# Raw expert weights all outside qT, loads issued in one run, and ScalarE makes the upper parts of three experts

## The chip, the cores and the metric

The kernel runs on all 8 cores of one Trainium2 chip. Each core works on 4 of the 32 batch elements, and nothing is exchanged between cores. The time is that of the slowest core, in microseconds on the device; the kernel before has a median of 149.12 us over 3 runs (148.98 to 160.44).

## The reference

The input x is 32 sequences of 128 rows by 128 values, with a context of the same shape. Two layers follow one another, each an attention and a feed-forward part that are added to x:

- A: layer norm, one-head attention of width 128 to the context, with the 32 largest of 128 scores of each row kept, softmax, and an output projection.
- B: layer norm, x into 64 values s, then for each of them 16 hinges relu(s * W1 + b1) weighted by W2 and summed, and a projection back to 128.
- C: layer norm (twice, the second with gamma and beta), 16-head attention of head width 64 to the context, softmax over all 128 keys, output projection, times tanh(gate).
- D: layer norm, a mixture of 8 experts. Gates are a softmax over 8 logits with the best two kept and normalised. Each expert is 128 to 512 (gelu) to 128.

```python
h = jnp.einsum('btd,edh->bteh', x, W1) + b1[None, None]
h = jax.nn.gelu(h, approximate=False)
eo = jnp.einsum('bteh,ehd->bted', h, W2) + b2[None, None]
return jnp.einsum('bte,bted->btd', g, eo)
```

## The kernel before

Everything lies in SBUF: x as 128 partitions by 4 x 128 values (J = 4 sequences, two pairs), kT and vC for part C, and the weights. Each engine has its own program, written out by hand in order, and the engines meet only at semaphores. There is no planner; what comes behind a wait on an engine waits as well.

**The experts.** Part D multiplies in 16 bits, with each 32-bit weight as the sum of two 16-bit numbers. For each expert e the weights w1 and w2 (256 KB each, 128 x 512 values) are loaded raw, multiplied by 256 in place, rounded to w1hi and w2hi, and the remainders go to w1lo and w2lo. All of this is GpSimd's `split_expert` (lines 286 to 298): four instructions with one tensor operand and two subtractions. Each split counts e_split up by one. TensorE's `layer1(e)` waits for e_split of at least e + 1. GpSimd splits expert 0 in part A, 1 and 2 after the bias of part B, 3 once xn for part C is complete (`xn_ok` of 12), then multiplies probabilities by reciprocals in part C (line 330, 16 times), and splits 4 to 7 at the end, beside part D.

**Where the raw weights lie.** qT, the queries of part C (128 x 8 x 512), is not used until C begins. Its first six blocks hold the raw weights of experts 0 to 2; experts 3 to 7 have w1raw and w2raw. So nothing may be written to qT before the splits of 0 to 2 are done. VectorE, before its first `copy_q0`, waits for e_split of 4 (`dve.wait_ge(e_split, E // 2)`), then for 3. ScalarE waits for 3 ahead of `copy_q(2)`.

**The loads.** SyncE issues every load from one queue: x, wa, ctxT, cols, rows and wk at the start. It then waits for part A's first two probabilities (a_p) and issues expert 0 and wv, waits for x_a and issues expert 1, waits for all xn of part B and issues expert 2 and wq, waits for five hinges (b_r) and issues experts 3 and 4, waits for b_g and issues experts 5 to 7, wo and b2e.

**Queries and scores of C.** x32 in two halves (pairs of sequences) is multiplied by wq in 8 blocks of 128 columns (`queries`, line 470) into two PSUM banks in turn. Block c may overwrite its bank when block c - 2 has been copied to qT. Blocks 0, 1, 6 and 7 are copied by VectorE (`copy_q0`, line 1056), blocks 2 to 5 by ScalarE (`copy_q`, line 802). TensorE's order is: blocks 0 and 1, the turning of the second half of xn, blocks 2 to 5, `scores(0)` (16 matmuls of line 501), blocks 6 and 7, the second half's queries (line 480), with `scores(1)` between. scores(0) waits for the copies of blocks 0 to 3. VectorE's row maxima (line 1037) follow each scores, then ScalarE's exponentials (line 810), VectorE's reciprocals and GpSimd's products.

**ScalarE around it.** In part B and the start of C it copies the key and value products with `copy_fill(f)` (line 699) and transposed x with `copy_x` (703) and `copy_x_c` (783), makes ten hinges (779), and loads the Exp table (688) as the last thing before `copy_q(2)`. `fill(f)` on TensorE needs copy_fill(f - 2) to be done.

Of the kernel before, what the change touches and what calls it, by code (L numbers as in the profile page):

```python
# [21 lines left out]
ALU = mybir.AluOpType  # L22
ACT = mybir.ActivationFunctionType
# [3 lines left out]
P = 128  # L27
B = 32
J = B // CORES
# [4 lines left out]
JP = J // 2  # L34
# [4 lines left out]
PE_H = INNER - DVE_H  # L39
UNITS = 2 * J  # L40
E, HID = 8, 512
# [3 lines left out]
W1SCALE = 256  # L45
W2SCALE = 256
# [32 lines left out]
def build(nc, t, out):  # L79
    with ExitStack() as ctx:  # L80
        def sb(name, shape, dt=F32):
            return ctx.enter_context(nc.sbuf_tensor(name, shape, dt))
# [4 lines left out]
        def blk(a, j, n=1):  # L87
# [11 lines left out]
        wv = sb("wv_sb", [P, CH * P])  # L99
        wo = sb("wo_sb", [P, CH, P])  # L100
        qT = sb("qT", [P, CH, N])
        IN_QT = 3
        w1raw = sb("w1raw", [P, E - IN_QT, HID])
        w2raw = sb("w2raw", [P, E - IN_QT, HID])
        raw = [(qT[:, e, :], qT[:, e + IN_QT, :]) if e < IN_QT else (w1raw[:, e - IN_QT, :], w2raw[:, e - IN_QT, :])
               for e in range(E)]
        ident = blk(wa, A_ID)

        stats = sb("stats", [P, J, 6])
# [46 lines left out]
        w1hi = sb("w1hi", [P, E, HID], F16)  # L156
        w1lo = sb("w1lo", [P, E, HID], F16)
        w2hi = sb("w2hi", [P, E, HID], F16)
        w2lo = sb("w2lo", [P, E, HID], F16)
# [27 lines left out]
        def pair(a, p):  # L187
# [16 lines left out]
        ld_e = [sem(f"ld_e{e}") for e in range(E)]  # L204
# [4 lines left out]
        var_ok, std_ok, xn_ok, turned, xT_ok = map(sem, ("var_ok", "std_ok", "xn_ok", "turned", "xT_ok"))  # L209
# [3 lines left out]
        a_max, a_neg, a_exp, a_p, a_t, a_tc, a_o, x_a = map(sem, ("a_max", "a_neg", "a_exp", "a_p", "a_t", "a_tc", "a_o", "x_a"))  # L213
# [5 lines left out]
        c_s, c_max, c_exp, c_rec, c_norm, c_t, c_tc, c_pv, c_o, c_out, bias_c, x_c = map(sem, (  # L219
            "c_s", "c_max", "c_exp", "c_rec", "c_norm", "c_t", "c_tc", "c_pv", "c_o", "c_out", "bias_c", "x_c"))  # L220

        e_split, d_hi, d_lo, d_x32, d_lg, d_lgs, d_gap, d_tanh, d_gate, d_gt, d_gtc, d_b2, d_b2a = map(sem, (
            "e_split", "d_hi", "d_lo", "d_x32", "d_lg", "d_lgs", "d_gap", "d_tanh", "d_gate", "d_gt", "d_gtc", "d_b2",
            "d_b2a"))
        d_l1, d_g, d_hhi, d_hlo, d_l2, d_comb = map(sem, ("d_l1", "d_g", "d_hhi", "d_hlo", "d_l2", "d_comb"))

# [1 line left out]

            return blk(bank(L1[0] if s == STEPS - 1 and i else L2[s % 2]), i)

        E_A, E_B, E_C = 1, IN_QT, IN_QT + 1
        NF = CH + 2 * J
        NORM_D = 3

# [3 lines left out]
        @block.sync  # L238
        def _(sp):
            sp.dma_start(x[:, :], t["x"]).then_inc(ld_x, 16)  # L240
            sp.dma_start(wa[:, :], t["wa"]).then_inc(ld_wa, 16)
            sp.dma_start(ctxT[:, :], t["ctxT"]).then_inc(ld_ctx, 16)
            sp.dma_start(cols[:, :], t["cols"]).then_inc(ld_cols, 16)
            sp.dma_start(rows[:, :], t["rows"]).then_inc(ld_rows, 16)
            sp.dma_start(wk[:, :], t["wk"]).then_inc(ld_wk, 16)

            def load_expert(e):
                sp.dma_start(raw[e][0], t["w1"][e]).then_inc(ld_e[e], 16)
                sp.dma_start(raw[e][1], t["w2"][e]).then_inc(ld_e[e], 16)

            sp.wait_ge(a_p, JP)
            load_expert(0)
            sp.dma_start(wv[:, :], t["wv"]).then_inc(ld_wv, 16)
            sp.wait_ge(x_a, JP)
            load_expert(1)
            sp.wait_ge(xn_ok, 2 * J)
            load_expert(2)
            sp.dma_start(wq[:, :], t["wq"]).then_inc(ld_wq, 16)
            sp.wait_ge(b_r, PE_H // 2)
            load_expert(3)  # L260
            load_expert(4)
            sp.wait_ge(b_g, 1)
            for e in range(5, E):
                load_expert(e)
            sp.dma_start(wo[:, :, :], t["wo"]).then_inc(ld_wo, 16)
            sp.dma_start(b2e[:, :], t["b2e"]).then_inc(ld_b2e, 16)
            for j in range(J):

                sp.wait_ge(d_comb, JP * (E * (j // JP) + E - 1) + j % JP + 1)
                sp.dma_start(out[:, P * j:P * (j + 1)], blk(acc, j)).then_inc(stored, 16)  # L270
            sp.wait_ge(stored, 16 * J)


        @block.gpsimd
        def _(pool):
            own = Own(pool, pool_own)
            pool.memset(eps[:, 0:1], LN_EPS)
            pool.memset(eps[:, 1:2], LN_EPS * LN_EPS).then_inc(eps_ok, 1)
            pool.wait_ge(ld_wa, 16)
            pool.wait_ge(ld_cols, 16)  # L280
            pool.tensor_tensor(diag[:, :, :], ident.unsqueeze(1).to_broadcast([P, PE_H, P]),
                               cols[:, C_W2:C_W2 + PE_H].unsqueeze(2).to_broadcast([P, PE_H, P]),
                               ALU.mult).then_inc(b_diag, 1)


            def split_expert(e):
                w1, w2 = raw[e]
                pool.wait_ge(ld_e[e], 32)
                one = own.did(pool.tensor_scalar(w1, w1, float(W1SCALE), 0.0, ALU.mult, ALU.add))
                two = own.did(pool.tensor_scalar(w2, w2, float(W2SCALE), 0.0, ALU.mult, ALU.add))  # L290
                own.after(one)
                three = own.did(pool.tensor_scalar(w1hi[:, e, :], w1, 1.0, 0.0, ALU.mult, ALU.add))
                own.after(two)
                four = own.did(pool.tensor_scalar(w2hi[:, e, :], w2, 1.0, 0.0, ALU.mult, ALU.add))
                own.after(three)
                pool.tensor_tensor(w1lo[:, e, :], w1, w1hi[:, e, :], ALU.subtract)
                own.after(four)
                pool.tensor_tensor(w2lo[:, e, :], w2, w2hi[:, e, :], ALU.subtract).then_inc(e_split, 1)

            def add_bias(bias, normed, mark):  # L300

                pool.wait_ge(xn_ok, normed)
                xv = x[:, :].rearrange("p (j d) -> p j d", j=J)
                pool.tensor_tensor(xv, xv, bias.unsqueeze(1).to_broadcast([P, J, P]), ALU.add).then_inc(mark, 1)

            pool.wait_ge(ld_rows, 16)
            pool.wait_ge(a_wvo, 1)
            own.did(pool.tensor_tensor(boA[:, :], blk(wvo, 1), blk(rows, R_BO), ALU.add))
            own.after()
            add_bias(boA[:, :], J, bias_a)  # L310
            for e in range(E_A):
                split_expert(e)

            add_bias(blk(rows, R_BOUT), 2 * J, bias_b)
            for e in range(E_A, E_B):
                split_expert(e)
            pool.wait_ge(tg_ok, 1)
            own.did(pool.tensor_scalar(boC[:, :], blk(rows, R_BC), tgate[:, 0:1], 0.0, ALU.mult, ALU.add))

            pool.wait_ge(xn_ok, 3 * J)  # L320
            for e in range(E_B, E_C):
                split_expert(e)
            for u in range(2 * UNITS):
                if u == 4:
                    own.after()
                    add_bias(boC[:, :], 3 * J, bias_c)

                pool.wait_ge(c_rec, u + 1)
                pv = pr[:, u % 4, :].rearrange("p (a n) -> p a n", n=P)
                pool.tensor_tensor(pv, pv, prec[:, u % 4, :].unsqueeze(2).to_broadcast([P, 4, P]),  # L330
                                   ALU.mult).then_inc(c_norm, 1)
            for e in range(E_C, E):
                split_expert(e)


# [349 lines left out]
        def _(act):  # L685
            def table(func):

                act.activation(scrap[:, 0:1], eps[:, 0:1], func)
# [7 lines left out]
            def copy_fill(f):  # L696
                act.wait_ge(f_mm, f + 1)
                dst = kT[:, f, :] if f < CH else vC[:, f - CH, :]
                act.activation(dst, bank(FILL[f % 2]), ACT.Copy).then_inc(f_copy, 1)

            def copy_x(n, p):
                act.wait_ge(turned, J * n + JP * (p + 1))
                act.activation(pair(x32, p), bank(TURN[p])[:, 0:HALF], ACT.Copy).then_inc(xT_ok, 1)

            act.wait_ge(eps_ok, 1)
            table(ACT.Sqrt)
            deviation(0, 0, 0)
# [60 lines left out]
            copy_fill(8)  # L768
            copy_fill(9)
            copy_x(1, 0)  # L770
            copy_fill(10)
            copy_x(1, 1)
            act.wait_ge(b_s, 2)
            act.wait_ge(b_c1, 1)
            for h in range(PE_H):
# [5 lines left out]
            def copy_x_c(p):  # L781
                act.wait_ge(turned, 2 * J + JP * (p + 1))
                act.activation(pair(x32, p), bank(TURN[p])[:, 0:HALF], ACT.Identity, scale=cols[:, C_GAMMA:C_GAMMA + 1],
                               bias=cols[:, C_BETA:C_BETA + 1]).then_inc(xT_ok, 1)

            copy_fill(11)
            copy_fill(12)
            deviation(2, 0, 1, 1.0 + LN_EPS)
# [3 lines left out]
            deviation(2, 1, 1, 1.0 + LN_EPS)  # L792
            copy_fill(15)
            table(ACT.Exp)


            def copy_q(c):
                if c == 2:

                    act.wait_ge(e_split, IN_QT)  # L800
                act.wait_ge(q_mm, c + 1)
                act.activation(qT[:, c, 0:HALF], bank(FILL[c % 2])[:, 0:HALF], ACT.Copy, scale=-SCALE_C).then_inc(q_copy, 1)

# [48 lines left out]
            for s in range(STEPS):  # L852
# [3 lines left out]
                for c in range(HC):  # L856
                    k = HC * (s % E) + c
# [23 lines left out]
        def _(dve):  # L881
# [221 lines left out]
                    next(steps, None)  # L1103


            dve.wait_ge(e_split, E // 2)
            dve.wait_ge(e_split, IN_QT)
            copy_q0(0)
            copy_q0(1)
            maxima(0)  # L1110
# [215 lines left out]
```

## Time and profile before

| | us |
|---|---|
| median of 3 runs | 149.12 |
| the profiled execution | 149.53 |
| its span (core 6, the slowest) | 147.8 |
| spans of the 8 cores | 144.4 to 147.8 |
| TensorE busy, core 6 | 125.9 (85%) |
| VectorE busy | 104.4 (71%) |
| ScalarE busy | 102.0 (69%) |
| GpSimd busy | 65.8 (45%) |

The span runs from the first to the last instruction of a core. The busy times are of instructions, and matmuls overlap in them. The granted clock is the share of full TensorE speed that the chip allowed.

### The profile page before, as it was taken

What the parts mean: (1) busy time and instruction counts of PE and PEld (TensorE: products, weight loads), DVE (VectorE), ACT (ScalarE), POOL (GpSimd) and SP (SyncE); (2) the same over time, 40 slices, a digit from 0 to 9 for tenths busy, and PEclk for the clock granted to TensorE, in tenths of its full rate; (3) what the DMA queues carried; (4) which work ended last, traced back from release to release, by engine and by line L of the source; (5) the groups of instructions that cost most, each with busy time, mean ns of one, the idle gap of its engine ahead of it and who ended that gap; (6) DMA issues with size and microseconds to landing.
All of it is one profiled execution on the core that took longest, in us unless ns stands there. A gap on an engine that the chain in (4) does not pass through costs nothing.

```text
span 147.8 us, 3217 instructions; the slowest of 8 cores (144.4 to 147.8 us)
## 1 busy us (share of the span) xinstructions
PE 125.9 (85%) x1136; PEld 97.1 (66%) x1136; DVE 104.4 (71%) x308; ACT 102.0 (69%) x290; POOL 65.8 (45%) x76
## 2 busy tenths in 40 slices
PE   0199989979942999999999779997949999999993
PEld 0067444456322668778878668986838899989993
DVE  0776995495722059955777998599999997776584
ACT  4147997594660548478877478899771898997960
POOL 0060419699365005763543348999998000000000
PEclk9999999999997589999999999999995999999999
DMA  4940295267992000000000000000000000100001
GB/s 107 238 150 0 42 232 154 59 232 209 234 328 82 0 0 0 0 7 0 7 2 0 0 4 0 0 4 0 0 0 4 2 0 4 36 4 2 0 4 36
DMA packets 4208, 8.07 MB, mean 55 GB/s; under 512 B 600, under 2 KB 1120, under 8 KB 4192
## 3 DMA queue, kind: packets, MB, share of 16 engines
q1 hardware_dynamic: 4192, 7.86, 18.9%
q8 instruction: 9, 0.15, 0.4%
q14 instruction: 7, 0.06, 0.1%
HBM read 7.60 MB, written 0.26 MB: 53 GB/s over the span
## 4 chain that ended last, share of the span: by engine, by line
PE 54%; DVE 18%; ACT 12%; issue 5%; DMA 4%; POOL 4%; SPq 1%; DVEq 0%
ACT pr L810 5%; PE ps L591 4%; PE ps L593 4%; PE ps L592 4%; DMA ctxT_sb<-ctxT 4%; PE ps L501 4%; PE ps L547 4%; PE ps L548 3%; PE ps L549 3%; PE ps L443 3%; PE ps L470 3%; PE ps L362 3%; PE ps L542 3%; DVE kT L1182 3%; PE ps L480 3%
## 5 line engine op out<-in xcount | busy, mean ns | idle before, releaser
L810 ACT ACTIVATE pr<-ps,nmax 128x128 f32<-128x128 f32 x64 | 22.7, 378 | 10.6 <-DVE nmax L1037 10.6
L330 POOL TENSOR_TENSOR pr<-pr,prec 128x512 f32<-128x512 f32 x16 | 16.7, 1042 | 26.0 <-DVE prec L1045 25.9
L859 ACT ACTIVATE kT<-ps,cols_sb 128x256 f32<-128x256 f32 x44 | 17.5, 475 | 5.8 <-PE ps L549 5.5
L591 PE MATMUL ps<-w2hi,kT 128*128 128x128 f16 x88 | 16.0, 224 | 3.1 <-DVE vA L1198 2.1
L547 PE MATMUL ps<-xhi,w1hi 128*128 128x256 f16 x64 | 17.9, 279 | 0.0
L548 PE MATMUL ps<-xlo,w1hi 128*128 128x256 f16 x64 | 17.9, 279 | 0.0
L549 PE MATMUL ps<-xhi,w1lo 128*128 128x256 f16 x64 | 17.7, 277 | 0.0
L593 PE MATMUL ps<-w2hi,kT 128*128 128x128 f16 x88 | 16.1, 225 | 0.0
L592 PE MATMUL ps<-w2lo,kT 128*128 128x128 f16 x88 | 16.1, 225 | 0.0
L1182 DVE TENSOR_TENSOR kT<-kT 128x1024 f16<-128x1024 f32 x10 | 12.7, 1269 | 4.0 <-ACT kT L873 3.9
L1037 DVE TENSOR_REDUCE nmax<-ps 128x4 f32<-128x512 f32 x16 | 10.6, 680 | 6.2 <-PE ps L501 6.2
L810 ACT ACTIVATION_READ_ACCUMULATOR pr<-ps,nmax 128x1 f32 x64 | 13.9, 216 | 0.0
L873 ACT ACTIVATE kT<-kT 128x1024 f16<-128x1024 f32 x11 | 11.6, 1054 | 0.9 <-ACT kT L859 0.4
L512 PE MATMUL ps<-wa_sb,pr 128*128 128x128 f32 x64 | 10.3, 283 | 2.3 <-POOL pr L330 2.3
L591 PEld LDWEIGHTS ps<-w2hi,kT 128*128 128x128 f16 x88 | 8.9, 101 | 4.2 <-ACT vC L873 2.3
L1052 DVE COPY pts<-ps 128x512 f32<-128x512 f32 x16 | 10.8, 678 | 0.4 <-PE ps L512 0.3
L470 PE MATMUL ps<-x,wq_sb 128*128 128x256 f32 x16 | 6.5, 548 | 4.6 <-DVE qT L1056 4.6
L501 PE MATMUL ps<-kT,qT 64*128 64x128 f32 x128 | 10.2, 304 | 0.0
L512 PEld LDWEIGHTS ps<-wa_sb,pr 128*128 128x128 f32 x64 | 6.9, 140 | 4.7 <-POOL pr L330 3.8
L501 PEld LDWEIGHTS ps<-kT,qT 64*128 64x128 f32 x128 | 8.6, 204 | 2.2 <-issue 2.2
L343 PE MATMUL ps<-wa_sb,xn 128*128 128x128 f32 x16 | 4.0, 329 | 6.4 <-DMA wa_sb<-wa 6.2
L1198 DVE SCALAR_TENSOR_TENSOR vA<-ps,gw,vA 128x128 f32<-128x128 f32 x28 | 8.5, 343 | 0.7 <-PE ps L593 0.7
(151 smaller groups left out, 347.4 us busy)
## 6 DMA issues: line engine op xcount, KB each, us to landing
qT<-w SPq DMA_DIRECT2D x6, 256.0 KB, 3.1
w1raw<-w SPq DMA_DIRECT2D x5, 256.0 KB, 4.7
w2raw<-w SPq DMA_DIRECT2D x5, 256.0 KB, 5.6
wk_sb<-wk SPq DMA_DIRECT2D x1, 512.0 KB, 7.4
wv_sb<-wv SPq DMA_DIRECT2D x1, 512.0 KB, 5.5
wq_sb<-wq SPq DMA_DIRECT2D x1, 512.0 KB, 4.4
wo_sb<-wo SPq DMA_DIRECT2D x1, 512.0 KB, 7.4
wa_sb<-wa SPq DMA_DIRECT2D x1, 384.0 KB, 4.9
```

Source lines behind the costliest of these rows:

```text
L330: pool.tensor_tensor(pv, pv, prec[:, u % 4, :].unsqueeze(2).to_broadcast([P, 4, P]), ALU.mult).then_inc(c_norm, 1)
L501: ins = pe.matmul(blk(bank(2 * (n % 2) + e), a), qT[r, 4 * g + a, P * j:P * (j + 1)], kT[r, 4 * g + a, P * j:P * (j + 1)], start=True, sto ...
L512: ins = pe.transpose(blk(bank(PT[u % 2]), a), blk(pr[:, u % 4, :], a), ident)
L547: pe.matmul(dst, wh, ah, start=True, stop=False)
L548: pe.matmul(dst, wh, al, start=False, stop=False)
L549: return pe.matmul(dst, wl, ah, start=False, stop=True)
L591: pe.matmul(result(s, i), hh, w2hi[:, e, w], start=(c == 0), stop=False)
L592: pe.matmul(result(s, i), hh, w2lo[:, e, w], start=False, stop=False)
L593: ins = pe.matmul(result(s, i), hl, w2hi[:, e, w], start=False, stop=(c == HC - 1))
L810: ins = act.activation(blk(pr[:, u % 4, :], a), blk(bank(u % 4), a), ACT.Exp, scale=-1.0, bias=nmax[:, u % 4, a:a + 1], accum_out=psums[:, ...
L859: act.activation(hid[s % 3][:, c, :], bank(L1[c])[:, 0:HALF], ACT.Gelu, scale=1.0 / W1SCALE, bias=cols[:, C_MB1 + k:C_MB1 + k + 1]).then_i ...
L1182: dve.tensor_tensor(hlo[s % 3], hid[s % 3], hhi[s % 3], ALU.subtract).then_inc(d_hlo, 1)
```

## The change

All eight experts get raw space of their own (w1raw and w2raw with 8 blocks each, 12 KB more in every partition), so that qT holds queries alone. The two waits of VectorE and the one of ScalarE for e_split go away. SyncE still waits for a_p, and then issues expert 0, wv, experts 1 and 2, wq, experts 3 to 5, wo, experts 6 and 7 and b2e with no further wait. ScalarE makes w1hi and w2hi of experts 1, 3 and 4 from the unscaled raw weights (one activation each, with the scale 256), at three places of its program, counted by e_hi. GpSimd, for these three experts, runs `split_rest`: it waits for the load and e_hi, scales both raw weights in place and makes w1lo and w2lo, four instructions instead of six.

```diff
--- before.py
+++ after.py
@@ -99,11 +99,8 @@
         wv = sb("wv_sb", [P, CH * P])
         wo = sb("wo_sb", [P, CH, P])
         qT = sb("qT", [P, CH, N])
-        IN_QT = 3
-        w1raw = sb("w1raw", [P, E - IN_QT, HID])
-        w2raw = sb("w2raw", [P, E - IN_QT, HID])
-        raw = [(qT[:, e, :], qT[:, e + IN_QT, :]) if e < IN_QT else (w1raw[:, e - IN_QT, :], w2raw[:, e - IN_QT, :])
-               for e in range(E)]
+        w1raw = sb("w1raw", [P, E, HID])
+        w2raw = sb("w2raw", [P, E, HID])
         ident = blk(wa, A_ID)
 
         stats = sb("stats", [P, J, 6])
@@ -219,8 +216,8 @@
         c_s, c_max, c_exp, c_rec, c_norm, c_t, c_tc, c_pv, c_o, c_out, bias_c, x_c = map(sem, (
             "c_s", "c_max", "c_exp", "c_rec", "c_norm", "c_t", "c_tc", "c_pv", "c_o", "c_out", "bias_c", "x_c"))
 
-        e_split, d_hi, d_lo, d_x32, d_lg, d_lgs, d_gap, d_tanh, d_gate, d_gt, d_gtc, d_b2, d_b2a = map(sem, (
-            "e_split", "d_hi", "d_lo", "d_x32", "d_lg", "d_lgs", "d_gap", "d_tanh", "d_gate", "d_gt", "d_gtc", "d_b2",
+        e_hi, e_split, d_hi, d_lo, d_x32, d_lg, d_lgs, d_gap, d_tanh, d_gate, d_gt, d_gtc, d_b2, d_b2a = map(sem, (
+            "e_hi", "e_split", "d_hi", "d_lo", "d_x32", "d_lg", "d_lgs", "d_gap", "d_tanh", "d_gate", "d_gt", "d_gtc", "d_b2",
             "d_b2a"))
         d_l1, d_g, d_hhi, d_hlo, d_l2, d_comb = map(sem, ("d_l1", "d_g", "d_hhi", "d_hlo", "d_l2", "d_comb"))
 
@@ -228,7 +225,7 @@
 
             return blk(bank(L1[0] if s == STEPS - 1 and i else L2[s % 2]), i)
 
-        E_A, E_B, E_C = 1, IN_QT, IN_QT + 1
+        E_A = 1
         NF = CH + 2 * J
         NORM_D = 3
 
@@ -245,24 +242,20 @@
             sp.dma_start(wk[:, :], t["wk"]).then_inc(ld_wk, 16)
 
             def load_expert(e):
-                sp.dma_start(raw[e][0], t["w1"][e]).then_inc(ld_e[e], 16)
-                sp.dma_start(raw[e][1], t["w2"][e]).then_inc(ld_e[e], 16)
+                sp.dma_start(w1raw[:, e, :], t["w1"][e]).then_inc(ld_e[e], 16)
+                sp.dma_start(w2raw[:, e, :], t["w2"][e]).then_inc(ld_e[e], 16)
 
             sp.wait_ge(a_p, JP)
             load_expert(0)
             sp.dma_start(wv[:, :], t["wv"]).then_inc(ld_wv, 16)
-            sp.wait_ge(x_a, JP)
-            load_expert(1)
-            sp.wait_ge(xn_ok, 2 * J)
-            load_expert(2)
+            for e in range(1, 3):
+                load_expert(e)
             sp.dma_start(wq[:, :], t["wq"]).then_inc(ld_wq, 16)
-            sp.wait_ge(b_r, PE_H // 2)
-            load_expert(3)
-            load_expert(4)
-            sp.wait_ge(b_g, 1)
-            for e in range(5, E):
+            for e in range(3, 6):
                 load_expert(e)
             sp.dma_start(wo[:, :, :], t["wo"]).then_inc(ld_wo, 16)
+            for e in range(6, E):
+                load_expert(e)
             sp.dma_start(b2e[:, :], t["b2e"]).then_inc(ld_b2e, 16)
             for j in range(J):
 
@@ -283,8 +276,19 @@
                                ALU.mult).then_inc(b_diag, 1)
 
 
+            def split_rest(e, k):
+                pool.wait_ge(ld_e[e], 32)
+                pool.wait_ge(e_hi, k)
+                one = own.did(pool.tensor_scalar(w1raw[:, e, :], w1raw[:, e, :], float(W1SCALE), 0.0, ALU.mult, ALU.add))
+                two = own.did(pool.tensor_scalar(w2raw[:, e, :], w2raw[:, e, :], float(W2SCALE), 0.0, ALU.mult, ALU.add))
+                own.after(one)
+                three = own.did(pool.tensor_tensor(w1lo[:, e, :], w1raw[:, e, :], w1hi[:, e, :], ALU.subtract))
+                own.after(two)
+                own.after(three)
+                pool.tensor_tensor(w2lo[:, e, :], w2raw[:, e, :], w2hi[:, e, :], ALU.subtract).then_inc(e_split, 1)
+
             def split_expert(e):
-                w1, w2 = raw[e]
+                w1, w2 = w1raw[:, e, :], w2raw[:, e, :]
                 pool.wait_ge(ld_e[e], 32)
                 one = own.did(pool.tensor_scalar(w1, w1, float(W1SCALE), 0.0, ALU.mult, ALU.add))
                 two = own.did(pool.tensor_scalar(w2, w2, float(W2SCALE), 0.0, ALU.mult, ALU.add))
@@ -312,14 +316,13 @@
                 split_expert(e)
 
             add_bias(blk(rows, R_BOUT), 2 * J, bias_b)
-            for e in range(E_A, E_B):
-                split_expert(e)
+            split_rest(1, 2)
+            split_expert(2)
             pool.wait_ge(tg_ok, 1)
             own.did(pool.tensor_scalar(boC[:, :], blk(rows, R_BC), tgate[:, 0:1], 0.0, ALU.mult, ALU.add))
 
             pool.wait_ge(xn_ok, 3 * J)
-            for e in range(E_B, E_C):
-                split_expert(e)
+            split_rest(3, 4)
             for u in range(2 * UNITS):
                 if u == 4:
                     own.after()
@@ -329,7 +332,8 @@
                 pv = pr[:, u % 4, :].rearrange("p (a n) -> p a n", n=P)
                 pool.tensor_tensor(pv, pv, prec[:, u % 4, :].unsqueeze(2).to_broadcast([P, 4, P]),
                                    ALU.mult).then_inc(c_norm, 1)
-            for e in range(E_C, E):
+            split_rest(4, 6)
+            for e in range(5, E):
                 split_expert(e)
 
 
@@ -702,6 +706,14 @@
                 act.wait_ge(turned, J * n + JP * (p + 1))
                 act.activation(pair(x32, p), bank(TURN[p])[:, 0:HALF], ACT.Copy).then_inc(xT_ok, 1)
 
+            def upper_w1(e):
+                act.wait_ge(ld_e[e], 32)
+                act.activation(w1hi[:, e, :], w1raw[:, e, :], ACT.Copy, scale=float(W1SCALE)).then_inc(e_hi, 1)
+
+            def upper_w2(e):
+                act.wait_ge(ld_e[e], 32)
+                act.activation(w2hi[:, e, :], w2raw[:, e, :], ACT.Copy, scale=float(W2SCALE)).then_inc(e_hi, 1)
+
             act.wait_ge(eps_ok, 1)
             table(ACT.Sqrt)
             deviation(0, 0, 0)
@@ -768,8 +780,10 @@
             copy_fill(8)
             copy_fill(9)
             copy_x(1, 0)
+            upper_w1(1)
             copy_fill(10)
             copy_x(1, 1)
+            upper_w2(1)
             act.wait_ge(b_s, 2)
             act.wait_ge(b_c1, 1)
             for h in range(PE_H):
@@ -783,6 +797,8 @@
                 act.activation(pair(x32, p), bank(TURN[p])[:, 0:HALF], ACT.Identity, scale=cols[:, C_GAMMA:C_GAMMA + 1],
                                bias=cols[:, C_BETA:C_BETA + 1]).then_inc(xT_ok, 1)
 
+            upper_w1(3)
+            upper_w2(3)
             copy_fill(11)
             copy_fill(12)
             deviation(2, 0, 1, 1.0 + LN_EPS)
@@ -792,12 +808,11 @@
             deviation(2, 1, 1, 1.0 + LN_EPS)
             copy_fill(15)
             table(ACT.Exp)
+            upper_w1(4)
+            upper_w2(4)
 
 
             def copy_q(c):
-                if c == 2:
-
-                    act.wait_ge(e_split, IN_QT)
                 act.wait_ge(q_mm, c + 1)
                 act.activation(qT[:, c, 0:HALF], bank(FILL[c % 2])[:, 0:HALF], ACT.Copy, scale=-SCALE_C).then_inc(q_copy, 1)
 
@@ -1103,8 +1118,6 @@
                     next(steps, None)
 
 
-            dve.wait_ge(e_split, E // 2)
-            dve.wait_ge(e_split, IN_QT)
             copy_q0(0)
             copy_q0(1)
             maxima(0)
```

## Rows read from the trace of the kernel before

**Rows 1.** Core spans, with the mean granted clock.

```profile
core 5: 146.9 us, clock 0.988
core 6: 147.8 us, clock 0.965
```

**Rows 2.** The page of core 6, in 40 equal slices: granted clock and GB/s.

```profile
PEclk9999999999997589999999999999995999999999
...
GB/s 107 238 150 0 42 232 154 59 232 209 234 328 82 0 0 0 0 7 0 7 2 0 0 4 0 0 4 0 0 0 4 2 0 4 36 4 2 0 4 36
```

**Rows 3.** Waits, core 6: waiting, awaited, us in total, times, longest.

```profile
PE ps L470 <- DVE qT L1056: 4.6, 1, 4.6
...
POOL w1raw L289 <- DVE xn L911: 3.7, 1, 3.7
```

**Rows 4.** Timeline, VectorE of core 6: start, duration, instruction, idle before.

```profile
25.14 1.35 DVE L911 TENSOR_SCALAR xn<-x_res,mv,rstd 128x128 f32<-128x128 f32 x2
...
30.75 0.54 DVE L994 TENSOR_SCALAR ps<-ps,cols_sb,negc 128x256 f32<-128x256 f32 x1
...
41.22 0.60 DVE L911 TENSOR_SCALAR xn<-x_res,mv,rstd 128x128 f32<-128x128 f32 x2
46.53 0.75 DVE L1056 TENSOR_SCALAR qT<-ps 128x256 f32<-128x256 f32 x2 [4.71 <-POOL w2lo L298]
...
84.30 0.16 DVE L1091 TENSOR_TENSOR newt<-newt 128x2 f32<-128x2 f32 x1
...
112.81 1.10 DVE L1091 TENSOR_TENSOR newt<-newt 128x2 f32<-128x2 f32 x1
```

**Rows 5.** Timeline, GpSimd of core 6.

```profile
45.34 1.16 POOL L298 TENSOR_TENSOR w2lo<-w2raw,w2hi 128x512 f16<-128x512 f32 x1
...
111.69 2.21 POOL L298 TENSOR_TENSOR w2lo<-w2raw,w2hi 128x512 f16<-128x512 f32 x1
```

**Rows 6.** Timeline, TensorE of core 6.

```profile
40.75 1.43 PE L470 MATMUL ps<-x,wq_sb 128*128 128x256 f32 x4
...
50.77 2.08 PE L501 MATMUL ps<-kT,qT 64*128 64x128 f32 x16
...
110.69 0.22 PE L591 MATMUL ps<-w2hi,kT 128*128 128x128 f16 x1 [2.07 <-DVE vA L1198]
```

**Rows 7.** Timelines of core 5 (first two) and core 0 (last two).

```profile
46.88 0.75 DVE L1056 TENSOR_SCALAR qT<-ps 128x256 f32<-128x256 f32 x2 [4.71 <-POOL w2lo L298]
...
50.99 1.16 PE L501 MATMUL ps<-kT,qT 64*128 64x128 f32 x16
...
48.61 1.16 PE L501 MATMUL ps<-kT,qT 64*128 64x128 f32 x16
...
53.96 0.37 ACT L810 ACTIVATE pr<-ps,nmax 128x128 f32<-128x128 f32 x1 [0.53 <-DVE nmax L1037]
```

**Rows 8.** Timeline, ScalarE of core 6.

```profile
27.77 0.60 ACT L699 ACTIVATE vC<-ps 128x512 f32<-128x512 f32 x1 [0.48 <-PE ps L362]
...
29.81 4.67 ACT L779 ACTIVATE hidB<-ps,c,cols_sb 128x256 f32<-128x256 f32 x10 [1.17 <-PE ps L436]
36.12 0.60 ACT L699 ACTIVATE vC<-ps 128x512 f32<-128x512 f32 x1 [1.65 <-PE ps L362]
...
42.74 0.20 ACT L688 ACTIVATE scrap<-eps 128x1 f32<-128x1 f32 x1
...
57.18 0.37 ACT L810 ACTIVATE pr<-ps,nmax 128x128 f32<-128x128 f32 x1 [0.67 <-DVE nmax L1037]
```

**Rows 9.** Loads, core 6: one issue on SyncE, then us to landing.

```profile
17.45 0.43 SPq L253 DMA_DIRECT2D wv_sb<-wv  x1
...
wk_sb<-wk SPq DMA_DIRECT2D x1, 512.0 KB, 7.4
wv_sb<-wv SPq DMA_DIRECT2D x1, 512.0 KB, 5.5
...
x_res<-x SPq DMA_DIRECT2D x1, 256.0 KB, 3.0
```

## The prediction

> **What bounds the kernel now.** The spans come first [rows 1]: core 6 is the slowest at 147.8 us and core 5 has 146.9; the profiled execution took 149.53 us, 1.7 outside the slowest core's span and 0.4 above the median of 149.12. In the slices of core 6 [rows 2] TensorE's granted clock stands at its upper level (2.4 GHz) except from slice 13 to 15 (44 to 55 us) and in slice 31, and the loads come in bursts up to 40 us. The list of waits [rows 3] names one hole in which TensorE does nothing for 4.6 us, ahead of the query matmuls of line 470; VectorE's qT copy, which they wait for, waits itself 4.71 us for GpSimd's w2lo [rows 4]. On GpSimd that is the last of the six instructions of expert 3's split, which starts when VectorE's xn of 41.22 us is out and ends at 46.50 [rows 4, 5]. VectorE copies at 46.53, as soon as this is done. The data that the copy needs is there: the matmuls of the first two query blocks begin at 40.75 and take 1.43 us for both [rows 6]. The wait protects qT, in which the raw weights of experts 0 to 2 lay; it is written as a wait for four splits, not three. So the hole is an ordering wait, on the path, in the slowest core and in the others alike.
>
> The hole costs more than its length. Behind it core 6's matmuls run at 0.5 of the clock for some 6 us [rows 2]; its first scores take 2.08 us for 16 matmuls where core 0, whose clock is back by then, takes 1.16 [rows 6, 7].
>
> **The change part by part**, on core 6's times.
>
> *The hole.* With no wait on e_split the copy can start when VectorE is free, at 41.22 + 0.60 = 41.82, so at 41.9 instead of 46.53: 4.6 us gained [rows 4]. GpSimd now splits expert 3 beside the copies. What does that do to VectorE? Its xn, SBUF to SBUF, took 1.35 us for two where 0.60 is usual, under GpSimd's w2lo [rows 4]; the copies from PSUM of line 994 took 0.54 with GpSimd splitting. The qT copies read PSUM, nearest to line 994: no cost taken, at most 0.75. The Trainium skill (GPSIMD Engine Reference, 1. Specifications) says that GpSimd shares its SBUF interfaces with VectorE instructions in a two-port mode or with two SBUF inputs. By it the PSUM copies would go free; were every VectorE instruction slowed, the sum would be 0.75 us worse.
>
> *ScalarE's two conversions for expert 4* come behind the Exp table load and ahead of copy_q(2). ScalarE is free at 42.74 + 0.20 = 42.94 [rows 8]. A 128x512 conversion isn't in the trace from SBUF to 16 bits; the nearest, the 128x512 copy from PSUM, takes 0.60 [rows 8]. Two: 1.2 us, so copy_q(2) starts at 44.1. Without them it could start about 43.3, when the third query block would be out; so 0.8 of the 1.2 are on the path (bounds 0 and 1.2). From there to scores(0) come the copies of blocks 2 and 3 on ScalarE, estimated at 0.35 each (half of the 0.60 of a copy twice as wide, and a little), then query block 5 on TensorE, estimated at 0.6 with its handover (two blocks took 1.43 [rows 6]): 45.4. That makes 3.5 us from the first qT copy to the first scores. Before it was 46.53 to 50.77, 4.24, on core 6 [rows 4, 6] and 46.88 to 50.99, 4.11, on core 5 [rows 7]. Gain 0.7 and 0.6.
>
> *The clock.* TensorE would be idle for about 1 us at 43.3 instead of 4.6. It was idle 2.07 us at 108.6 to 110.7 on core 6 [rows 6] and the clock went to the lower level (1.2 GHz) in slice 31, half a microsecond later; the hole of 4.6 did it on all cores. An idle of 1 us is nearer to none: I take it that the clock stays up. From scores(0) to the start of the exponentials behind scores(1), core 6 took 50.77 to 57.18, 6.41 us [rows 6, 8]; core 0, at the upper level, 48.61 to 53.96, 5.35 [rows 7]. Core 6 gains 1.06, cores 0 and 5 nothing. Behind that point every wait is by semaphore on the same engines, so the whole rest moves up unchanged.
>
> *Expert 1 and 3 on ScalarE.* upper_w1(1) goes ahead of copy_fill(10), in front of which ScalarE idles 0.48; upper_w2(1) goes into 1.17 us of idle before the hinges of 29.81; both conversions of expert 3 (1.2) into the 1.65 idle before the copy of 36.12 [rows 8]. Of the first 0.12 stick out: 0.1 lost. copy_fill(10) and copy_x(1,1) queue behind it and the hinges wait for the latter; if the cover is gone each conversion costs its 0.6.
>
> *GpSimd.* A split loses its two conversions (from six instructions of 4.6 us in all to four of 3.4), for experts 1, 3 and 4. The first two end earlier than needed: GpSimd idles 3.7 us before expert 3 [rows 3], which also covers the wait for e_hi (ScalarE's second conversion of expert 1 ends about 29.2). Expert 4's lies in the tail of splits which follows the last probabilities and ends at 113.9 [rows 5]. TensorE never waits for it, but VectorE's small instructions do: the newt product of 112.81 takes 1.10 against 0.16 at 84.30 without GpSimd [rows 4], and in front of 110.69 TensorE waits 2.07 for VectorE [rows 6]. A tail shorter by 1.2 us frees between 0 and 0.94; I take 0.5, as VectorE also runs long instructions there.
>
> *The loads.* All are issued at once from the end of the first probabilities at 16.6 on; none was on the path. wv is issued at 17.45 and lands 5.5 later, 22.95 [rows 9], in the same place as before. Expert 1 (0.52 MB) is next; at the 232 GB/s of a loaded slice [rows 2] it lands at 25.2, and ScalarE wants it at 27.2. wq, expert 2 and expert 3 follow at 2.3 us per half megabyte: wq at 29.7, needed at 40.75; expert 3 at 32, wanted at 34.5; wo and the rest by 42, for later stages. SP has nothing else to issue until the outputs. Moved cost: 0.
>
> **The sum.** Core 6: 147.8 - 4.6 - 0.7 - 1.1 - 0.5 + 0.1 = 141.0. Core 5: 146.9 - 4.6 - 0.6 - 0.5 + 0.1 = 141.3, now the slowest. Plus 1.7 is 143.0 for an execution like the profiled one, less 0.4 for the median: **142.6 us**.
>
> **Rivals.**
> - *The clock still falls* in the query section, since ScalarE's late copies leave TensorE little to do from 42.4 to 45. Then the 4.24 and 6.41 us of core 6 stay (at the slow rate the conversions of expert 4 are hidden), and 4.6 + 0.4 is all: 142.8 of span, 144.1 us. For it: core 6's second fall followed an idle time of only 2.07. Against: cores 0 and 5 have the same program there and kept 0.988 over the span, and up to 42 TensorE works without a break. The Trainium skill (TensorE: Matmul & The Clock Gate, Part 1: The HAM clock gate) adds that the gate watches activity on a free-running grid, so a given idle time does not always make it fall. By that rule some of eight cores could fall where others don't, and the time would be this rival's if the slowest does.
> - *Better than the sum*: expert 4's conversions cover nothing that matters (0.8), the tail frees 0.94, and the fall in slice 31 goes away too: 142.6 - 0.8 - 0.4 is 141.4; the last changes core 6 alone. Against: ScalarE's order fixes the first, and the second depends on VectorE's instruction of the moment.
> - *The loads arrive late.* If transfers issued together shared the engines evenly, expert 1 would land with the last of 5.8 MB, at 16.6 + 5.8 MB / 232 GB/s = 41.6 us. Then upper_w1(1) holds ScalarE from 27.2, and with it copy_x(1,1), the hinges and TensorE: up to 14.4 us, 157 us, slower. It leaves no gain when expert 1 lands 6.6 us late, at 33.8, and slower by 2% from 36.8. Against it: of the first burst x was issued first and landed in 3.0 us, wk last in 7.4 [rows 9], in the order of issue. The Trainium skill (DMA: Bandwidth & Descriptors, Queues, rings and completion order) says each DMA engine takes the descriptors of a ring in order; by it the landing is at 25.2. A milder form, half the rate, gives a stall of under 1 us and stays in the range.
> - *The hole is refilled*: copy_q0 finds another late thing at 42. Of the queries, wq and xn I find none late, so what is left is ScalarE, already counted. If ScalarE cost 3 us more, 145.5.
>
> **How the numbers follow.** The forecast's case has 0.63, the clock 0.16, the better case 0.09, late loads 0.07 (of which 0.04 bad enough to be slower), a refilled hole 0.05. This measurement tells 2%, 3.0 us, from no change: faster is below 146.1. The forecast, the clock and the better case are faster, 0.88, and so is about half of the mild loads and of the refilled hole, 0.03 in all. The range goes from the better case less 0.8 (the slowest two cores differ by 0.9, so the slowest may start its hole that much sooner) to the clock's case plus 0.75 for slowed copies and a little more: 140.6 to 145.0. Faster 0.91, within 2% 0.05, slower 0.04.
>
> **What would show it.** VectorE's first qT copy right behind xn, at 42, with no wait; two ScalarE conversions (about 0.55 to 0.6 each) behind the Exp table load, then copy_q(2); scores(0) 3.5 us after the first qT copy and 1.2 us long; granted clock 1.00 from 42 to 55; expert 1's landing before 27; the tail of splits 1.2 us shorter. Wrong would be a ScalarE wait for a DMA at its first conversion, TensorE still at 0.5 in the scores, or VectorE's qT copies taking 1 us.

## The result

The changed kernel takes 142.59 us (median of 4 runs, 141.74 to 143.0), the kernel before 149.44 (median of 4); the ratio is 0.954, 95% interval 0.948 to 0.961. The forecast was 142.6, in a range of 140.6 to 145.0. The ratios, here and below, leave out disturbed executions such as the 160.44 us of the kernel before; the medians keep them.

The profiled execution is the fastest of the four, 141.74 us with a span of 140.0. Cores and their clocks, two of eight rows:

```profile
core 0: 140.0 us, clock 0.988
core 1: 139.8 us, clock 1.000
```

Against [rows 1] the spread between cores has shrunk, from 144.4 to 147.8 before to 138.6 to 140.0 now. The slices of core 0, the slowest, answer to [rows 2]:

```profile
PEclk9999999999999999999999999999986999999999
...
GB/s 99 237 186 0 2 169 258 339 283 306 300 2 0 0 0 0 5 0 7 2 0 0 5 2 0 0 5 0 0 0 2 5 0 5 37 7 0 0 5 37
```

The dip of the granted clock at slices 13 to 15 is gone; the one in part D (now slices 30 and 31) is still there. The loads are one block that ends at 39 us. The place of the hole, on core 0's timeline of VectorE (start, duration, instruction, idle before):

```profile
40.90 0.60 DVE L926 TENSOR_SCALAR xn<-x_res,mv,rstd 128x128 f32<-128x128 f32 x2
41.42 0.91 DVE L1071 TENSOR_SCALAR qT<-ps 128x256 f32<-128x256 f32 x2
```

TensorE's timeline there:

```profile
40.43 1.43 PE L474 MATMUL ps<-x,wq_sb 128*128 128x256 f32 x4
...
41.92 1.16 PE L474 MATMUL ps<-x,wq_sb 128*128 128x256 f32 x4
43.99 1.13 PE L474 MATMUL ps<-x,wq_sb 128*128 128x256 f32 x4 [0.91 <-ACT qT L817]
45.05 1.16 PE L505 MATMUL ps<-kT,qT 64*128 64x128 f32 x16
```

And ScalarE's:

```profile
42.53 0.61 ACT L711 ACTIVATE w1hi<-w1raw 128x512 f16<-128x512 f32 x1
43.05 0.61 ACT L715 ACTIVATE w2hi<-w2raw 128x512 f16<-128x512 f32 x1
43.57 0.64 ACT L817 ACTIVATE qT<-ps 128x256 f32<-128x256 f32 x2
```

VectorE goes from xn into the qT copies without a wait, where [rows 4] had 4.71 us. TensorE's idle time is 0.91 instead of 4.6 [rows 3], and what ends it is ScalarE's copy, behind the two conversions of expert 4. The scores take 1.16 us.

Three marks in each core's timelines split its span into four parts, which serve all experiments below: up to the first qT copy; from it to the first scores (**d1**); from these to the exponentials behind scores(1), the third of the program (**d2**); from there to the end of the span (**end**). The first part differs from core to core, 40.07 to 41.42 us in the changed kernel. With the clock at its upper level in the query section, d1 and d2 repeat within 0.01 there, and the end within 0.2.

| | first qT copy | d1 | d2 | end | span |
|---|---|---|---|---|---|
| before, core 6 | 46.53 | 4.24 | 6.41 | 90.62 | 147.8 |
| before, core 5 | 46.88 | 4.11 | 5.35 | 90.56 | 146.9 |
| changed, core 0 | 41.42 | 3.63 | 5.35 | 89.60 | 140.0 |

From core 6 to core 0 that is 5.1 + 0.6 + 1.1 + 1.0 = 7.8 us.

### The profile page after: what moved, and what is told of

The parts are those of the page before. It is cut to its first block, busy times and chain, and to the rows that moved or that the text cites. A ratio compares the mean times of both kernels' runs of the same rounds, so it can differ in the third digit from the quotient of the medians.

```text
span 140.0 us, 3220 instructions; the slowest of 8 cores (138.6 to 140.0 us)
## 1 busy us (share of the span) xinstructions
PE 122.6 (88%) x1136; PEld 94.9 (68%) x1136; DVE 102.6 (73%) x308; ACT 104.7 (75%) x296; POOL 62.4 (45%) x70
## 4 chain that ended last, share of the span: by engine, by line
PE 54%; DVE 19%; ACT 15%; issue 5%; DMA 4%; POOL 1%; SPq 1%; DVEq 0%
ACT pr L825 5%; PE ps L366 5%; DMA ctxT_sb<-ctxT 4%; PE ps L595 4%; PE ps L597 4%; PE ps L596 4%; DVE kT L1195 4%; PE ps L447 3%; PE ps L551 3%; PE ps L505 3%; PE ps L553 3%; PE ps L552 3%; PE ps L546 3%; PE ps L484 3%; ACT L692 3%
## 5 line engine op out<-in xcount | busy, mean ns | idle before, releaser
L595 PE MATMUL ps<-w2hi,kT 128*128 128x128 f16 x88 | 15.3, 219 | 2.3 <-DVE vA L1211 2.1
L597 PE MATMUL ps<-w2hi,kT 128*128 128x128 f16 x88 | 15.4, 220 | 0.0
L596 PE MATMUL ps<-w2lo,kT 128*128 128x128 f16 x88 | 15.4, 220 | 0.0
L505 PE MATMUL ps<-kT,qT 64*128 64x128 f32 x128 | 9.3, 285 | 0.0
L505 PEld LDWEIGHTS ps<-kT,qT 64*128 64x128 f32 x128 | 7.8, 187 | 1.8 <-issue 1.8
L363 PE MATMUL ps<-ctxT_sb,wk_sb 128*128 128x512 f32 x16 | 8.2, 606 | 0.8 <-ACT kT L703 0.7
```

What stands on the lines that cost most here:

```text
L505: ins = pe.matmul(blk(bank(2 * (n % 2) + e), a), qT[r, 4 * g + a, P * j:P * (j + 1)], kT[r, 4 * g + a, P * j:P * (j + 1)], start=True, sto ...
L595: pe.matmul(result(s, i), hh, w2hi[:, e, w], start=(c == 0), stop=False)
L596: pe.matmul(result(s, i), hh, w2lo[:, e, w], start=False, stop=False)
L597: ins = pe.matmul(result(s, i), hl, w2hi[:, e, w], start=False, stop=(c == HC - 1))
```

## The experiments

Ratios are to the kernel before, run on the same chip in the same rounds; its median there was 148.92 for the first four, 148.67 for the fifth (the wait put back) and the last, 149.82 for the four between.

**One wait alone**, in the kernel before:

```diff
-            dve.wait_ge(e_split, E // 2)
             dve.wait_ge(e_split, IN_QT)
```

> The kernel before with one of VectorE's two waits taken out, the one for four splits; the wait for three, which is what qT needs, stays. Nothing else differs. Theory 1 (the hole is the ordering wait on expert 3's split, and costs its length and the half-rate clock behind it): VectorE's first qT copy starts right behind xn, the granted clock is 1.00 from 42 to 55 us, and with no ScalarE conversions ahead of copy_q(2) the first scores come 2.7 us behind the first qT copy (3.0 in the changed kernel). The tail of splits stays 23.5 us, so 0.9 of the changed kernel's gain is missing: 142.5 to 143.5 us, a ratio of 0.955 to 0.96. Theory 2 (GpSimd's lighter splits and the early loads carry the gain): no more than 2 us of it, 147 or above.

Measured: 142.19 us, ratio 0.960 (0.954 to 0.965). The span of core 2, one of three slowest within 0.1:

```profile
core 2: 140.2 us, clock 0.988
```

VectorE's timeline of that core:

```profile
41.04 0.60 DVE L911 TENSOR_SCALAR xn<-x_res,mv,rstd 128x128 f32<-128x128 f32 x2
41.55 0.91 DVE L1056 TENSOR_SCALAR qT<-ps 128x256 f32<-128x256 f32 x2
```

TensorE's:

```profile
42.05 2.34 PE L470 MATMUL ps<-x,wq_sb 128*128 128x256 f32 x8
44.32 1.16 PE L501 MATMUL ps<-kT,qT 64*128 64x128 f32 x16
```

The deletion of one line, with the raw weights still in qT, gives as much as the change, within the error. It gets there by other parts: d1 is 2.77, d2 5.35, the end 90.5, so 0.86 less than the changed kernel at the queries and 0.9 more at the end. qT only ever needed three splits; the wait for the fourth guarded nothing in this kernel. Theory 2 falls.

**Raw space alone**: w1raw and w2raw with 8 blocks, all three waits for splits out, the rest as before.

> The kernel before with raw space of their own for all experts and no wait for splits ahead of the queries; loads gated as before, GpSimd makes all parts. Theory 1: the same as the kernel with one wait taken out, within 0.5 us, since the wait for three splits ends at 37.8 us and never held anything. Theory 2: the sharing of qT itself held something (a load or a copy), so this is faster than that kernel by 1 us or more.

Measured: 142.24 us, ratio 0.956 (0.951 to 0.961); d1 2.77, d2 5.35, end 90.45 to 90.63 on all cores. It is the kernel with one wait less. The space by itself gives nothing.

**A busy hole**, in the kernel before:

```diff
             turn_x(2, 1, bank(TURN[1]))
+            for _ in range(5):
+                pe.matmul(bank(ACCB), blk(wk, 0), ctxT[:, :], start=True, stop=True)
             queries(range(2, CH - 2))
```

> The kernel before with all its waits, and five extra 128x512 matmuls (keys of block 0, result unused) on TensorE in the hole, some 4.3 us of work. The hole stays; only the clock should differ. Theory 1 (the half rate behind the hole is worth 0.8 to 1.9 us): the granted clock stays 1.00 from 42 to 55, first qT copy to first scores falls from 4.2 to about 2.8 us and scores to the third exponentials from 6.4 to 5.3: 147.0 to 148.3 us, ratio 0.985 to 0.993. Rival (the clock behind the hole is hidden by ScalarE and VectorE, or the extra matmuls push the queries back as much): 149.0 or above.

Measured: 147.08 us, ratio 0.987 (0.983 to 0.992). TensorE of core 5, the slowest:

```profile
42.32 4.46 PE L639 MATMUL ps<-ctxT_sb,wk_sb 128*128 128x512 f32 x10
47.09 2.36 PE L470 MATMUL ps<-x,wq_sb 128*128 128x256 f32 x8 [0.32 <-DVE qT L1058]
49.38 1.16 PE L501 MATMUL ps<-kT,qT 64*128 64x128 f32 x16
```

Each extra matmul leaves two records, so the five are the x10. The hole in VectorE is as long as before (4.71 us, first qT copy at 46.61), but the granted clock of the query section stays up in every core, d1 is 2.77 and d2 5.35. Useless matmuls make the kernel 1.9 us faster by the ratio. Core by core, d1 and d2 together cost 10.65 us before on core 6 and 9.46 on core 5, and 8.12 here: the clock behind the hole was worth 2.5 us on the slowest core and 1.3 on core 5.

**The loads gated as before**, in the changed kernel: SyncE's four waits (x_a, xn_ok, b_r, b_g) are back in their places.

> The changed kernel with the loads gated as in the kernel before; raw space, ScalarE's conversions and the lighter splits as changed. Theory 1 (no load is on the path, so issuing them early gives nothing): within 0.4 us of the changed kernel, 142.2 to 143.0, unless expert 1, issued at 21.4 and landed 3 to 4 us later, and expert 3, issued at 32, come late for ScalarE: upper_w1(3) at 34.0 would then wait until 36 to 38, which lies ahead of copy_fill(11) and costs 1 to 2 us: 143.5 to 144.5. Rival (early loads are part of the gain by themselves): slower by 1 us or more with no ScalarE wait for a load in the trace.

Measured: 144.93 us, ratio 0.975 (0.970 to 0.980), 2.2% above the changed kernel's. ScalarE's timeline of core 4, the slowest:

```profile
37.75 0.63 ACT L715 ACTIVATE w1hi<-w1raw 128x512 f16<-128x512 f32 x1 [3.93 <-DMA w2raw<-w]
```

TensorE's:

```profile
39.44 1.98 PE L370 MATMUL ps<-wv_sb,ctxT_sb 128*128 128x512 f32 x4 [2.30 <-ACT vC L707]
```

ScalarE stands at its first conversion of expert 3 for 3.93 us (1.49 to 3.93 over the cores), the value copies queue behind it, and TensorE waits 2.30 for one. From the first hinge to the first qT copy it is 14.38 us on this core against 11.94 in the changed kernel. d1 (3.57) and the end (89.5) are within 0.1 of the changed kernel's. So the early loads bring nothing by themselves, as the kernels above showed, and are what makes ScalarE's conversions of expert 3 free. The size was off: a cost of 1 to 2 us had been expected, and it is 2.4 on the slowest core.

**The wait put back** in the changed kernel, in front of `copy_q0(0)`:

```diff
+            dve.wait_ge(e_split, E // 2)
             copy_q0(0)
```

> The changed kernel with the one wait put back: VectorE's first qT copy waits for four splits again, though qT no longer holds raw weights. Theory 1 (the wait is the change's gain; the split it waits for is now 3.6 us instead of 4.7): a hole of 3.6 us with the copy right behind GpSimd's w2lo, ScalarE's two conversions of expert 4 hidden in it. Whether the clock falls is open: with it falling on the slowest core 4.2 and 6.4 us behind, without 2.8 and 5.35; 145.3 to 147.3 us. Rival (it is the free raw space or the early loads that matter and the wait was harmless): 142.6 to 143.5.

Measured: 147.36 us, ratio 0.992 (0.988 to 0.996). VectorE's timeline of core 4, the slowest:

```profile
45.67 0.76 DVE L1071 TENSOR_SCALAR qT<-ps 128x256 f32<-128x256 f32 x2 [3.73 <-POOL w2lo L288]
```

TensorE's:

```profile
46.15 3.78 PE L474 MATMUL ps<-x,wq_sb 128*128 128x256 f32 x8 [3.63 <-DVE qT L1071]
49.86 1.67 PE L505 MATMUL ps<-kT,qT 64*128 64x128 f32 x16
```

Of the change's 4.6% only 0.8% is left with that line back. An idle time of 3.63 us also makes the clock fall, on all eight cores. d1 is 3.65 to 4.19 over the cores and d2 5.34 to 6.03. The lighter split shortens the hole by 1 us, from 4.71 to 3.73; with the early loads and the free space in place the rest of it is still there.

Next, the two places where the changed kernel still loses, and the end.

**Expert 4's conversions in ScalarE's idle times.**

```diff
             upper_w2(3)
+            upper_w1(4)
             copy_fill(11)
+            upper_w2(4)
             copy_fill(12)
...
             table(ACT.Exp)
-            upper_w1(4)
-            upper_w2(4)
```

> The changed kernel with ScalarE's two conversions of expert 4 moved from behind the Exp table load into ScalarE's idle times of 0.61 and 1.11 us ahead of copy_fill(11) and copy_fill(12). Theory 1 (they delay copy_q(2) and the first scores by 0.86): first qT copy to first scores falls from 3.63 to 2.77, nothing else moves; 141.5 to 142.0 us. Rival (another wait takes their place, or the fills are delayed as much): 3.63 or a first qT copy that is late, 142.6.

Measured: 141.51 us, ratio 0.948 (0.943 to 0.952). d1 is 2.77 on all cores and the end 89.5 to 89.6: ScalarE's two conversions cost 0.86 where they stood.

**Expert 4's lower parts ahead of part C** (`split_rest(4, 6)` right behind `split_rest(3, 4)`).

> The changed kernel with expert 4's lower parts made by GpSimd right behind expert 3's, ahead of part C's first product, where GpSimd idles 4.24 us (45.2 to 49.4), and so 3.4 us less in the tail of splits beside part D. Theory 1 (the 0.9 us that the tail gave came from VectorE's small instructions, which are held by GpSimd's splits): the time from the third exponentials to the end falls from 89.6 to 87.5 to 89.0, the first product stays at 49.4; 140.8 to 142.0 us. Rival (the 0.9 came from ScalarE's or TensorE's own side and the tail's length is of no account): 89.6 stays, 142.6.

Measured: 140.67 us, ratio 0.943 (0.937 to 0.949). The end is 87.5 on all cores, 2.1 less for a tail of splits of 16.8 instead of 22.5 us. TensorE's waits of part D, first in the changed kernel (core 5, whose clock doesn't fall):

```profile
94.47 0.22 PE L595 MATMUL ps<-w2hi,kT 128*128 128x128 f16 x1 [0.16 <-DVE kT L1195]
102.73 0.22 PE L595 MATMUL ps<-w2hi,kT 128*128 128x128 f16 x1 [2.06 <-DVE vA L1211]
107.28 0.49 PE L347 MATMUL ps<-wa_sb,xn 128*128 128x128 f32 x2 [1.74 <-DVE xn L926]
```

and here (core 5):

```profile
96.61 0.22 PE L595 MATMUL ps<-w2hi,kT 128*128 128x128 f16 x1 [0.84 <-DVE kT L1195]
103.72 0.22 PE L595 MATMUL ps<-w2hi,kT 128*128 128x128 f16 x1 [0.90 <-DVE vA L1211]
```

3.96 us of waiting for VectorE become 1.74, and this 2.2 is the 2.1 of the end. In the kernel before, core 5 waited 0.85 + 2.07 + 1.73 = 4.65 at the same three places.

**Both edits.**

> Both: the conversions of expert 4 in ScalarE's idle times and its lower parts ahead of part C. If the two effects lie in different places they add: 2.77 us to the first scores and the shorter end, 140.0 to 141.3 us. GpSimd's splits then end at 48.6, when the first product is due; if they are late there, the first product and with it up to 0.5 us is lost.

Measured: 139.61 us, ratio 0.937 (0.932 to 0.942). d1 2.77, end 87.7. They add, but for 0.2: GpSimd's four splits end as the first product is due.

**ScalarE makes all upper parts of experts 3 to 7**, on top of both; experts 5 to 7 by `split_rest`:

```diff
             for n in range(UNITS - 1):
+                if n == 1:
+                    upper_w1(5)
+                    upper_w2(5)
+                elif 2 <= n < 6:
+                    (upper_w1 if n % 2 == 0 else upper_w2)(6 + (n - 2) // 2)
                 exps(2 * n + 2)
```

> As the kernel with both, and ScalarE also makes the upper parts of experts 5 to 7, in its idle times of 1.91 and four times 0.84 us ahead of the exponentials in part C; GpSimd's tail is then three splits of four instructions, about 10.5 us instead of 22.5. Theory 1: VectorE's newt products and the gates are free of GpSimd from about 94 on; the end falls to 86 to 88 us behind the third exponentials, part C is not longer: 138.5 to 140.5 us. Rival (part C is bound by ScalarE as much as by VectorE, so each conversion of 0.52 is paid there): part C is 2 to 3 us longer and takes the gain back, 141 to 142.

Measured: 137.74 us, ratio 0.926 (0.918 to 0.934), the lowest of this study, 3% below the changed one by the ratios. VectorE's timeline of core 2, the slowest:

```profile
96.53 0.85 DVE L1099 TENSOR_SCALAR var<-mv 128x2 f32<-128x2 f32 x1
97.41 0.17 DVE L1102 TENSOR_SCALAR newt<-var 128x2 int32<-128x2 int32 x1
...
99.83 0.16 DVE L1111 TENSOR_TENSOR newt<-newt 128x2 f32<-128x2 f32 x1
```

TensorE's one wait for VectorE in part D:

```profile
98.26 0.22 PE L595 MATMUL ps<-w2hi,vC 128*128 128x128 f16 x1 [0.34 <-DVE vA L1216]
```

And GpSimd's last instruction of that core:

```profile
95.40 1.95 POOL L288 TENSOR_TENSOR w2lo<-w2raw,w2hi 128x512 f16<-128x512 f32 x1
```

Up to GpSimd's end at 97.35 VectorE's instructions on two values per partition are stretched, to 0.85 here; from then on they take 0.15 to 0.17. The end is 85.5 to 85.6, 2.0 less than with expert 4 ahead alone. From the third exponentials to the start of the last product it is 32.4 us, against 32.3 with both edits alone: the six conversions cost less than 0.1, and ScalarE's idle times there were real. (With expert 4 ahead alone it is 32.2; the 0.2 that the two edits lost when added is mostly here.)

**Nothing left beside part D**: on top of that, GpSimd's last twelve instructions between the products of part C.

> As the kernel in which ScalarE makes all upper parts, with the last twelve GpSimd instructions (scaling and lower parts of experts 5 to 7) put one or two at a time between the products of part C, where GpSimd idles 0.94 to 2.30 us, so that nothing is left beside part D. The end behind the third exponentials stood at 90.5, 89.6, 87.5 and 85.55 us for tails of 23.5, 22.5, 16.8 and 13.6 us. Theory 1 (what is left of the tail, 13.6 us, still holds VectorE's gate instructions, which lie right behind the last product): 83.5 to 85 us to the end, if part C stays as long; 135.5 to 137.2 us. Rival (part C's loop is bound by VectorE and GpSimd in turn, so its products and VectorE's reciprocals are late for the inserted instructions): part C grows by 1 to 3 us, 137.5 to 140.

Measured: 138.66 us, ratio 0.930 (0.922 to 0.939). Theory 1 falls, the rival holds. VectorE's timeline of core 5, the slowest:

```profile
75.58 1.00 DVE L1136 SCALAR_TENSOR_TENSOR newt<-newt 128x2 f32<-128x2 f32 x1
76.61 1.08 DVE L1130 TENSOR_TENSOR newt<-newt 128x2 f32<-128x2 f32 x1
77.62 0.68 DVE L1091 COPY pts<-ps 128x512 f32<-128x512 f32 x1
```

TensorE's:

```profile
78.35 1.09 PE L549 MATMUL ps<-pts,vC 128*64 128x128 f32 x16 [1.08 <-DVE pts L1091]
```

The interleaved splits hold the newt instructions of the first pair (the layer norm's steps to the reciprocal deviation, two values per partition), which lie among part C's own, and TensorE waits 1.08 for the copy behind them. From the third exponentials to the last product it is 33.9 us, 1.6 more. From the start of the last product to the end of the span it is 52.8, against 53.2 with 13.6 us of tail, 55.3 with 16.8, 57.4 with 22.5 and 58.4 with 23.5. The last 13.6 us of the tail are nearly free.

## Why the prediction was right, and where it was not

- **The hole** [rows 3, 4]. Right. The copy starts right behind xn; taking the wait out of the kernel before gives as much as the change, and putting it back leaves 0.8% of 4.6%.
- **Expert 4's conversions.** Priced at 1.2 on ScalarE with 0.8 on the path; they took 1.04 (0.52 each, back to back) and cost 0.86. d1 was put at 3.5 and is 3.63.
- **The clock.** Right, and now isolated: with the hole kept and TensorE busy in it, 1.9 us of the kernel's time come back. d2 of 5.35 came from core 0 [rows 7] and is 5.35 in every kernel whose clock stays up. TensorE's 0.91 us idle leaves the clock up on all eight cores (granted 1.00 from 41 to 60 us), 3.63 makes it fall on all eight (0.82 to 0.91 there). That agrees with the Trainium skill (TensorE: Matmul & The Clock Gate, Part 1: The HAM clock gate), by which idleness throttles the array and activity releases it. The second dip was not worth a term: cores with and without it have ends equal within 0.15, 90.62 and 90.56 for cores 6 and 5 before.
- **VectorE's qT copies beside GpSimd.** Right to take no cost for GpSimd. Two took 0.91 instead of 0.75 [rows 4], but each takes 0.42, with GpSimd's scaling beside them from 41.59 on. The second begins at 41.90, right behind the second query block's matmuls (40.43 + 1.43 = 41.86); after a hole these are long done, and it follows the first in 0.34. With the loads gated, where VectorE comes later, the pair takes 0.85 and the second again begins behind the matmuls (42.56 + 1.37 = 43.93, copy at 43.97). So the 0.16 is a wait for TensorE, which the prediction did not have.
- **Experts 1 and 3 on ScalarE.** A loss of 0.1 was forecast, none is seen: from the first hinge to the first qT copy it is 11.94 us here and 11.93 with one wait less, from the first copy_x of part B to the hinges 2.82 and 2.89, and the conversions lie in idle time (0.65 is left of 1.17 before the hinges, 0.61 of 1.65 later [rows 8]).
- **The tail.** The term that was mis-sized, and misplaced. 0.5 was forecast, 0.95 measured, for a tail that is 1.0 shorter (22.5 us instead of 23.5) and not 1.2. I had put it at the newt product of 112.81 [rows 4]; that one still takes 1.11 at 105.02. What came free is earlier: TensorE's first wait for VectorE in part D, 0.16 instead of 0.85 on core 5. From the end of the last product to the matmul behind that wait it is 11.04 us instead of 12.01, so the whole gain lies ahead of it; 0.69 is this wait, and where the rest lies is not shown. The bound of 0.94 for one instruction was no bound for the sum: the end moves on with the tail, by 2.1 us for the 5.7 from 22.5 to 16.8 and by 2.1 for the next 3.2.
- **The loads.** Right that none is on the path and that they land in time, so the late-loads rival did not happen. wv was put at 22.95 as before; it lands at 17.30 + 6.8 = 24.1. Expert 1 was put at 25.2 and lands at 18.97 + 6.7 = 25.7 on core 0 and at 17.95 + 8.3 = 26.3 on core 5, where ScalarE's conversion begins at 26.72: in time, by 0.5. I also left out the converse, that the early loads are what covers expert 3's conversions: ScalarE waits 3.93 us when they are gated, TensorE 2.30.
- **The sum.** 142.6 against 142.59, with errors that cancel. The profiled span of 140.0 is 1.3 below the 141.3 of the sum: 0.7 because the slowest core's first hinge came at 29.48 and not at core 5's 30.16, 0.2 because the hole gave 4.8 and not 4.6 (the copy starts 0.52 behind the start of xn, not 0.68), 0.1 for the conversion not lost, 0.45 for the tail, less 0.13 in d1. The first is scatter between executions: with the loads gated as before, the latest first hinge of a core is at 30.16 in the kernel before, 29.62 with one wait less and 29.90 with the busy hole. The median run lies 0.85 above the profiled one, where I had taken 0.4 below. So it is luck that the median was met to 0.01; that the hole and the clock's fall behind it would go is not.

What it got right it got from one row: a 4.7-us wait that names its releaser. What it did not ask is whether the rest of the change is needed. It isn't, for this gain: ScalarE's conversions give 0.95 at the end and take 0.86 at the queries.

## What to carry to other kernels

When an engine's longest wait ends at an ordering semaphore, read the count it waits for against what the buffer needs: one line may be the whole change, and the restructuring around it can be judged apart. Price such a hole with the slow matmuls behind it; filling it with useless matmuls measures that part alone. Work moved to a less busy engine pays where it fills a measured idle time, and costs most of its length ahead of an instruction that others wait for; here the same 1.04 us of conversions cost 0.86 in one place and nothing in another.

## What the runs showed of the hardware

- VectorE's steps to the reciprocal deviation, on two values per partition, take 0.14 to 0.17 us alone and 0.55 to 1.11 beside GpSimd's 128x512 instructions. A scaling of 0.62 us on GpSimd can take 1.66 there, and a subtraction of 1.16 can take 2.21 [rows 5]. VectorE's qT copies, 128x256 out of PSUM, take 0.42 with and without GpSimd beside them. The cost to the kernel depends on which VectorE instructions lie beside the splits: 1.0 us per us of tail from 23.5 to 22.5, 0.37 from 22.5 to 16.8, 0.66 from 16.8 to 13.6, 0.03 for the rest.
- The two conversions on ScalarE, 128x512 from 32 to 16 bits out of SBUF, run at a distance of 0.52 us, 0.61 to 0.68 each.
- The sixteen loads of 256 KB, issued without a wait between them, land after medians of 8.3 and 8.7 us, against 3.1 to 5.6 when gated; the busiest slice moved 339 GB/s against 328 before.
